# Norms, gate and routing woven into the mixing periods, slots by row scatters through DRAM, VectorE taking over GpSimd's large passes

## The chip, the cores and the metric

The kernel runs on one core of a Trainium2 chip. The metric is the device time of one execution in microseconds (us), lower being better; it is the median of three runs. The engines are PE (TensorE), DVE (VectorE), ACT (ScalarE), POOL (GpSimd) and SP (SyncE, which here only issues transfers); each works through its own list of instructions in order, and semaphores order them against each other.

## The reference

4096 tokens of 256 numbers (4 sequences of 1024) go through a residual sum of two branches that share one normalised input. The first is an RWKV block, the second a mixture of 8 experts with two chosen per token:

```python
xn = layernorm(x)
h  = layernorm(xn) * g1 + b1;  hh = h shifted by one token
k, v, r = (h*mk + hh*(1-mk)) @ Wk.T, (... mv ...) @ Wv.T, (... mr ...) @ Wr.T
p = max(-1e38, tm_first + k);  a/b from exp(-1e38 - p), exp(tm_first + k - p) and v
x1 = xn + sigmoid(r) * (a/b) @ Wo.T
h  = layernorm(x1) * g2 + b2;  hh = h shifted by one token
kk = (h*cmk + hh*(1-cmk)) @ Wkey.T            # 1024 wide
x2 = x1 + sigmoid((... cmr ...) @ Wcr.T) * (silu(kk) @ Wval.T)
gains, experts = top-2 of xn @ gate.T, each with a jitter-masked softmax
ffn = sum over the 2 experts of gain * (silu(xn @ w1.T) * (xn @ w3.T)) @ w2.T
out = x + x2 + ffn
```

## The kernel before

**Tiling.** The tokens lie in 8 blocks of 512 (4 tiles of 128 partitions). Products of the mixing part run in three passes of rounded 32-bit halves: each factor is split into a high part (written by ACT) and a low part (value minus high part), and PE adds high·high, low·high and high·low, 512 columns at a time (L1271, L1305, L1317). Expert weights are split into 16-bit halves in the same way.

**Norm stage.** A loop over the 8 blocks loads x, takes mean and variance on DVE (L826, L831), the inverse root on POOL (L507, L510), normalises on DVE (L838), stores the result to `xn_scratch` in DRAM, and computes the gate's logits (PE L1218, L1232; ACT L647, L651). ACT and POOL split the mixing weights beside it (L640, L520).

**Periods.** `periods` runs steps -1 to 9. In a steady step p three blocks are in work: block p+1 in its first half (layernorm, key, value and receptance products, weighting), block p in its second half (output product, residual L1057, second layernorm, mixes) and block p-1 in the wide product (eight key products through silu into eight value products). Beside them expert p is prepared: its weights lie in the single buffer `stage`; ACT squares them (L724), PE sums the squares (L1388), DVE takes the maximum and a power of two as scale (L1121 to L1137), ACT writes the 16-bit high halves `ehi` (L702), DVE the low halves `elo` (L1036), SP stores both to `ew_scratch` (L464, L466) and only then loads the next expert into `stage` (L469), since `elo` reads it last (`w_lo`). POOL makes the large differences and sums of a period: `dif` (L539), the low halves (L544), the output sum (L566) and `av*rb` (L588).

**Routing.** In step -1 DVE does the whole top-2 choice, the gains and the slot arithmetic alone, one operation at a time, each waiting for the one before it (L877 to L948). In step 0 the token and gain of every slot come from one-hot products: DVE (L956 to L964) and POOL (L532) build one-hot matrices, PE multiplies them (`permute`, L1257), DVE reads the tables (L972 to L977).

**Expert loop.** 71 tiles of 128 slots: POOL gathers rows of `xn_scratch` (L606), PE multiplies (L1433 to L1453), POOL adds the rows to `out` in DRAM (L615). The first expert weights are loaded from `ew_scratch` near the end of the periods (L475).

Of the kernel before, what the change touches and what calls it, by code (L numbers as in the profile page):

```python
# [5 lines left out]
ALU = mybir.AluOpType  # L30
# [33 lines left out]
XS = 1024.0  # L64

# [5 lines left out]
N_CONST = 17  # L71
R_EXP = (12, 24)
R_PICKS = 28
# [3 lines left out]
AT = {MK: 0, MR: 0, MV: 1, CMK: 2, CMR: 2}  # L77


def build(nc, x, vecs, gate, wmix, wexp, out):  # L80
    ctx = ExitStack()
    with ctx:
# [15 lines left out]
        def S(name):  # L98
            return ctx.enter_context(nc.semaphore(name))

# [6 lines left out]


        id32 = tensor("id32", [P, P], F32)
        id16 = tensor("id16", [P, P], F16)  # L110
        ones = tensor("ones", [P, NJ * E], F32)
        ones16 = tensor("ones16", [P, P], BF16)
        lane = tensor("lane", [P, P], F32)
# [3 lines left out]
        tfp = tensor("tfp", [P, HC], F32)  # L117
        gw = tensor("gw", [P, HC, E], F32)
        halfneg = tensor("halfneg", [P, BJ], F32)
        spare = tensor("spare", [P, 1], F32)  # L120
        slot_from = tensor("slot_from", [P, NT], I32)
# [3 lines left out]
        tile_off = tensor("tile_off", [P, NT], I32)  # L125
        unx = tensor("unx", [P, NT], F32)
        uny = tensor("uny", [P, NT], F32)
        unscale = tensor("unscale", [P, E, 3], F32)
# [10 lines left out]
        late = place[0]  # L139
        chi = [tensor(f"chi{u}", [P, HC, BT], F32R) for u in range(2)]  # L140
        clo = [tensor(f"clo{u}", [P, HC, BT], F32R) for u in range(2)]
# [5 lines left out]
        early = place[0]  # L147
        stage = tensor("stage", [P, 3, EW // 3], F32)
        stage_b_at = place[0]
        squares_at = place[0]  # L150
        ehi = tensor("ehi", [P, 3, EW // 3], F16)
        squares = tensor_at("squares", [P, 3, 4, H], BF16, squares_at)
# [7 lines left out]
        h2t = [tensor(f"h2t{u}", [P, HC, BT + 1], F32) for u in range(2)]  # L160
# [3 lines left out]
        mixf = [tensor(f"mixf{n}", [P, HC, BT], F32) for n in ("_kr", "_v", "_c")]  # L164
        av = tensor("av", [P, HC, BT], F32)
        stats = [tensor(f"stats{k}", [P, BJ, 6], F32) for k in range(2)]
        mv = [tensor(f"mv{k}", [P, BJ, 2], F32) for k in range(2)]
        rstd = [tensor(f"rstd{k}", [P, BJ], F32) for k in range(2)]
        big = tensor("big", [P, 3], F32)
        pw2 = tensor("pw2", [P, 3], F32)  # L170
        pwi = tensor("pwi", [P, 3], F32)
        scl = tensor("scl", [P, 3], F32)
        whi_at = place[0]
# [4 lines left out]

        RING = 4
        place[0] = late  # L180
        x0 = [tensor(f"x0_{v}", [P, BJ, H], F32) for v in range(RING)]
        xq = [tensor(f"xq{v}", [P, BJ, H], F32) for v in range(RING)]
        before = tensor("before", [P, P], F32)
        down = tensor("down", [P, NJ, E], F32)
        logit = tensor("logit", [P, NJ, E], F32)
        assert place[0] <= early


        HG = 4
        NX = NT + 1  # L190
        place[0] = late + 3 * 4 * HC * BT
        onelo = [[tensor(f"onelo{u}{k}", [P, HG, P], F32R) for k in range(TOPK)] for u in range(2)]
        onehi = [[tensor(f"onehi{u}{k}", [P, HG, NX], F32) for k in range(TOPK)] for u in range(2)]
        hirow = [[tensor(f"hirow{u}{k}", [P, HG, 3, NX], F32R) for k in range(TOPK)] for u in range(2)]
        assert place[0] <= early

# [12 lines left out]

        at = late  # L210
        routes = {}

        def rt(name, shape, dt=F32):
            nonlocal at
            routes[name], at = sb("rt_" + name, shape, dt, at)
            return routes[name]
# [3 lines left out]
        ew_d = nc.dram_tensor("ew_scratch", (E * P, 2 * EW), F16, kind="Internal").ap()  # L220

        def block_rows(d, b):

            return d[bass.ds(b * BT, BT), :].rearrange("(j p) n -> p j n", p=P)


        class Signal:

# [11 lines left out]

        passed = Signal("passed")
        const_ld, const_ok = D("const_ld"), Signal("const_ok")

        n_ld = [D(f"n_ld{v}") for v in range(RING)]
        n_stats, n_mv, n_eps, n_rstd = Signal("n_stats"), Signal("n_mv"), Signal("n_eps"), Signal("n_rstd")
        n_xn = Signal("n_xn", 2)
        n_st = [D(f"n_st{v}", 1) for v in range(RING)]
        n_tp = Signal("n_tp", 4)
        n_xt = Signal("n_xt", 2)
        n_lg = Signal("n_lg", 2)  # L250
        n_logit = Signal("n_logit", 2)

        r_dve, r_act, r_pe = Signal("r_dve"), Signal("r_act"), Signal("r_pe")

        r_one = Signal("r_one")
        r_hot = Signal("r_hot")
        r_part = Signal("r_part")
        r_perm = Signal("r_perm", 2)
        r_slots = Signal("r_slots")
        r_ready = Signal("r_ready")  # L260
# [61 lines left out]
        def periods(eng, step):  # L322


            for p in (-1, 0, 1):
                step(p // 2, p % 2)
# [1188 lines left out]
```

## Time and profile before

| | us |
|---|---|
| median of the runs | 900.24 (899.18 to 901.68) |
| the profiled execution | 899.66 |
| its span | 897.9 |
| until the eighth of 8 norm blocks is stored and xn read back | about 57 |
| until the steady periods (first period from 184.9) | 184.9 |
| six steady periods, to 485.0 | 300.1 |
| to the expert loop's first product (547.6) | 62.6 |
| expert loop | 350.3 |

The profile is one execution on the chip. Its span is 1.8 us shorter than the time measured for it, and that time is 0.6 us under the median. Over the span PE is busy 82%, DVE 64%, POOL 46%, ACT 43%. A row of the timeline gives start, duration, engine, line and operation, what is written from what (partitions x elements) and, in brackets, how long the engine was idle before it and what ended that. SPq is SP's queue; its rows are the issues of transfers.

### The profile page before, as it was taken

The numbers are of one execution on the slowest core, as the hardware profiler recorded it, in microseconds if no ns is written. First come the engines' busy times: TensorE is split into PE (matmuls) and PEld (weight loads), VectorE is DVE, ScalarE is ACT, GpSimd is POOL, SyncE is SP. The second block draws the span as 40 slices with busy tenths as digits, with TensorE's granted clock in tenths as the row PEclk, the third lists the DMA queues.
The fourth block names the chain that finished last, engine by engine and source line by source line (L and its number), as shares of the span: only waits on it lengthen the run. The fifth ranks groups of instructions, "written<-read, shape, count | busy, mean of one in ns | idle before, by whom it ended". The sixth has DMA issues, their size and how long they took to land. (4 is left out here: it accounts for less than half of the span.)

```text
span 897.9 us, 13931 instructions
## 1 busy us (share of the span) xinstructions
PE 735.7 (82%) x4022; PEld 542.9 (60%) x4023; DVE 575.9 (64%) x943; ACT 389.8 (43%) x599; POOL 414.9 (46%) x308
## 2 busy tenths in 40 slices
PE   3945246479888888889798898999999999999990
PEld 3944244367666666666576675666666666666560
DVE  5958897987879899898889664333333333333330
ACT  2313004247473746647475632444444444444340
POOL 3622275545343534445371321455555555555532
PEclk9956756789999999999999999999999999999996
DMA  9431000040412305050404188533333333333331
GB/s 327 171 128 70 1 1 23 0 164 1 166 46 84 128 9 196 5 187 23 166 23 140 48 337 308 124 60 59 54 56 56 56 59 58 58 58 48 57 42 23
DMA packets 41410, 81.34 MB, mean 91 GB/s; under 512 B 3904, under 2 KB 33600, under 8 KB 40096
## 3 DMA queue, kind: packets, MB, share of 16 engines
q1 hardware_dynamic: 27744, 62.28, 19.2%
q0 software_dynamic: 13632, 18.62, 12.7%
q8 instruction: 19, 0.31, 0.1%
q14 instruction: 15, 0.12, 0.0%
HBM read 50.48 MB, written 30.41 MB: 90 GB/s over the span
## 5 line engine op out<-in xcount | busy, mean ns | idle before, releaser
L615 POOL DMA_INDIRECT out<-yb,slot_to x71 | 112.5, 1584 | 144.2 <-issue 110.2
L1181 DVE SCALAR_TENSOR_TENSOR hh<-ps,gsc,sa 128x512 f32<-128x512 f32 x71 | 53.3, 751 | 154.0 <-ACT sa L773 154.0
L1433 PE MATMUL ps<-ew,xthi 128*128 x568 | 145.8, 379 | 2.0 <-SPq L475 1.7
L773 ACT ACTIVATE sa<-ps,unx 128x512 f32<-128x512 f32 x71 | 48.8, 688 | 148.7 <-PE ps L1433 148.7
L1453 PE MATMUL ps<-ew,hthi 128*128 x568 | 97.2, 273 | 3.0 <-DVE htlo L1188 3.0
L606 POOL DMA_INDIRECT xg<-xn_scratch,slot_from x71 | 70.9, 999 | 46.6 <-PE ps L1280 29.0
L1433 PEld LDWEIGHTS ps<-ew,xthi 128*128 128x128 f16 x568 | 55.6, 98 | 53.4 <-issue 2.4
L1305 PE MATMUL ps<-skhi,whi 128*128 128x512 f32 x128 | 54.4, 425 | 39.9 <-DVE sklo L1027 39.9
L1433 PE MATMUL ps<-ew,xtlo 128*128 x284 | 84.5, 379 | 0.0
L1188 DVE TENSOR_TENSOR htlo<-ps,hthi 128x512 f16<-128x512 f32 x71 | 49.1, 692 | 50.6 <-ACT hthi L780 50.6
L544 POOL TENSOR_TENSOR clo<-mixf_c,chi 128x1024 fp32r<-128x1024 f32 x16 | 39.5, 2470 | 86.0 <-ACT chi L682 83.8
L1453 PE MATMUL ps<-ew,htlo 128*128 x284 | 77.4, 273 | 0.0
L1271 PE MATMUL ps<-chi,whi 128*128 128x512 f32 x160 | 65.7, 411 | 3.7 <-POOL clo L544 1.9
L1271 PE MATMUL ps<-clo,whi 128*128 128x512 f32 x160 | 63.7, 398 | 0.0
L1271 PE MATMUL ps<-chi,wlo 128*128 128x512 f32 x160 | 63.7, 398 | 0.0
L1453 PEld LDWEIGHTS ps<-ew,hthi 128*128 128x128 f16 x568 | 55.4, 98 | 11.7 <-issue 4.0
L1271 PE MATMUL ps<-fhi,whi 128*128 128x512 f32 x96 | 41.6, 434 | 23.4 <-DVE flo L991 13.6
L1305 PEld LDWEIGHTS ps<-skhi,whi 128*128 128x128 f32 x128 | 24.2, 189 | 55.6 <-DVE sklo L1027 49.6
L693 ACT ACTIVATE skhi<-ps 128x512 fp32r<-128x512 f32 x64 | 38.1, 595 | 43.2 <-PE ps L1271 43.2
L507 POOL TENSOR_SCALAR rstd<-mv 128x4 f32<-128x4 f32 x24 | 7.3, 304 | 105.3 <-DVE mv L831 105.3
L786 ACT ACTIVATE yb<-ps,uny 128x256 f32<-128x256 f32 x71 | 33.7, 475 | 46.5 <-PE ps L1453 46.5
L1305 PE MATMUL ps<-skhi,wlo 128*128 128x512 f32 x128 | 51.4, 401 | 0.0
(185 smaller groups left out, 1779.0 us busy)
## 6 DMA issues: line engine op xcount, KB each, us to landing
stage<-wexp_in SPq DMA_DIRECT2D x8, 1536.0 KB, 10.2
ew<-ew_scratch SPq DMA_DIRECT2D x16, 768.0 KB, 9.1
ew_scratch<-ehi SPq DMA_DIRECT2D x8, 768.0 KB, 3.3
ew_scratch<-elo SPq DMA_DIRECT2D x8, 768.0 KB, 5.4
x<-x_in SPq DMA_DIRECT2D x8, 512.0 KB, 8.1
xn_scratch<-xq SPq DMA_DIRECT2D x8, 512.0 KB, 5.4
xx<-x_in SPq DMA_DIRECT2D x8, 512.0 KB, 3.3
xn<-xn_scratch SPq DMA_DIRECT2D x8, 512.0 KB, 3.8
```

Of the source, the lines that this page charges most:

```text
L544: pool.tensor_tensor(dst[:], mixf[AT[m]][:], hi[:].bitcast(F32), ALU.subtract).then_inc(*m_low[m].one)
L606: pool.indirect_dma_start(out=xg[i % XR][:], out_offset=None, in_=xn_d, in_offset=rows_of(slot_from, i)).then_inc(*e_g[i % XR].one)
L615: pool.indirect_dma_start(out=out, out_offset=rows_of(slot_to, i), in_=yb[i % YR][:], in_offset=None, compute_op=ALU.add).then_inc(*e_add.one)
L693: act.activation(skhi[q % 3][:], ps[:, 6 + q % 2, :], ACT.Silu)
L773: act.activation(sa[u][:], ps[:, 3 - 2 * u, :], ACT.Silu, scale=unx[:, bass.ds(i, 1)]).then_inc(*e_sa.one)
L786: act.activation(yb[v][:], ps[:, 7, 0:H], ACT.Copy, scale=uny[:, bass.ds(i, 1)]).then_inc(*e_y.one)
L1181: dve.scalar_tensor_tensor(hh[u][:], ps[:, 4 - 2 * u, :], gsc[:, bass.ds(i, 1)], sa[u][:], ALU.mult, ALU.mult).then_inc(*e_h.one)
L1188: dve.tensor_tensor(htlo[u][:], ps[:, HT[u], :], hthi[u][:], ALU.subtract).then_inc(*e_htlo.one)
L1271: last = pe.matmul(ps[:, bank, :], ww[:, a:a + P], t[:, c, :], start=(c == 0 and i == 0), stop=(c == HC - 1 and i == 2))
L1305: last = pe.matmul(ps[:, m, :], ww[:, a:a + P], t[q % 3][:], start=(q == 0 and i == 0), stop=(q == KQ - 1 and i == 2))
L1433: last = pe.matmul(ps[:, bank, :], t[u][:, c * P:(c + 1) * P], ew[:, bass.ds(off + (part + w + c * F), F)], start=(c == 0 and n == 0), sto ...
L1453: last = pe.matmul(ps[:, 7, 0:H], t[u][:, k * P:(k + 1) * P], ew[:, bass.ds(off + (part + W2 + k * H), H)], start=(k == 0 and n == 0), sto ...
```

## The change

It rewrites the order of the first 550 us as straight-line code.

- **Prologue.** The norm stage loop and the steps -1 and 0 are gone; the first two blocks' mixing work is written in between the norms of the 8 blocks. The first layernorm of the mixing part works on an already normalised block, whose variance follows from the first norm (`second_root`, POOL), so that it is a scale alone and runs on ACT (`first_norm`); the second one's normalisation moves to ACT too (`second_norm`). The gate's weights become the stationary factor, with a turn back (`gate_out`, `logits`). The low halves of the mixing weights move from POOL to DVE.
- **Periods 1 to 9.** DVE does what POOL did: `shifted`, all `low`s, `summed`, `av*rb`. ACT does `deltas`. POOL keeps the roots. The experts' preparation is one period later: period p prepares expert p-1, and its squares stand second on ACT's list of the period.
- **Routing.** Its parts stand one by one in periods 1 to 5. In place of one-hot products POOL scatters 64 x 128 rows of 512 bytes, whose first 8 bytes are token and gain, to `slot_scratch` in DRAM (`put_slots`, 24, 24 and 16 in periods 4, 5 and 6). An ACT-issued transfer of 9088 pieces of 8 bytes blanks these first 8 bytes in the prologue, and another reads them back at the end of period 7 (`tabs`); `route_rows` in period 8 uses them.
- The expert loop is unchanged but for where the weights lie (`home`) and six experts loaded early in place of five.

The core of the diff:

```diff
-            with dve.Fori(0, NB // RING) as s:
-                norm_spread(RING * s, s, 0)
...
+            def first_norm(b):
...
+                act.wait_ge(*a_r1.at(R1_AT[b]))
+                need(act, m_tp[1], b - 1)
+                for j in range(BJ):
+                    last = act.activation(hn[:, j, :], xn[b % 2][:, j, :], ACT.Copy, scale=r1[:, b * BJ + j:b * BJ + j + 1])
+                last.then_inc(*m_hn[0].one)
+            act.dma_start(slot_d[:, 0:2].rearrange("(t p) c -> p t c", p=P),
+                          blank[:].rearrange("p (t c) -> p t c", c=2)).then_inc(*r_zero.one)
+            for p in range(1, NB + 2):
+                n, a, c, e = p + 1, p, p - 1, p - 1
+                if there(n):
+                    first_norm(n)
+                if there(e):
+                    expert_squares(e)
+                if there(c):
+                    gates(c)
...
+                if p == NB - 1:
+                    act.wait_ge(*r_sc.at(TOPK * NJ))
+                    act.dma_start(tabs[:], slot_d[:, 0:2].rearrange("(t p) c -> p t c", p=P)).then_inc(*r_tab.one)
+            def expert_squares(e):
+
+                act.wait_ge(*w_ld.at(e + 1))
+                need(act, w_st, 2 * e)
-                    sp.wait_ge(*w_lo.at(p + 1))
...
+                if there(p - 1):
+                    e = p - 1
+                    sp.wait_ge(*w_lo.at(e + 1))
...
+                    if e + 1 < E:
+                        sp.dma_start(stage_flat, wexp[(e + 1) * P:(e + 2) * P, :]).then_inc(*w_ld.one)
-                pool.tensor_tensor(xx[u][:], xx[u][:], xn[u][:], ALU.add).then_inc(*m_acc.one)
...
-                pool.tensor_tensor(av[:], av[:], rb[:], ALU.mult).then_inc(*m_wkv.one)
+            def put_slots(i):
+
+                pool.indirect_dma_start(out=slot_d, out_offset=rows_of(slot, i), in_=pay[:, 2 * i:2 * i + ROW],
+                                        in_offset=None).then_inc(*r_sc.one)
+            PUT = 24
+            for p in range(1, NB):
+                mix_root(p)
...
+                for i in range((p - 4) * PUT, min((p - 3) * PUT, TOPK * NJ)) if p >= 4 else ():
+                    put_slots(i)
-            def hot(g):
-
...
+                dve.wait_ge(*r_tab.at(1))
+                done(dve.tensor_copy(slot_gain[:], tabs[:, :, 1]))
```

Two places of the engines' lists. On ACT, around the squares of the expert weights (L724 before, L666 after), in the middle of a steady period, before:

```order
L682 ACTIVATE fhi_109<-mixf_kr 128x1024 [waits m_mix5,m_r]
L671 REGISTER_ALU
L673 ACTIVATE h2t_106<-ps,vec 128x512 [waits m_tp2]
L673 ACTIVATE h2t_106<-ps,vec 128x512
L691 REGISTER_ALU
L693 ACTIVATE skhi_89<-ps 128x512 [waits m_val,m_kk]
L695 ACTIVATE skf_86<-ps 128x512 [waits m_sklo]
L722 REGISTER_ALU
L723 ISA [waits w_ld]
L724 ACTIVATE squares<-stage 128x3072 [waits w_st]
```

`w_ld` is the arrival of the stage load. After, at the head of a period, from the end of the one before it:

```order
L673 ACTIVATE ehi<-stage,scl 128x1024
L599 ACTIVATE chi_117<-mixf_vc 128x1024 [waits m_mix8,m_kk]
L572 ACTIVATE hn<-xn_139,r_80 128x256 [waits m_tp2,a_r1,m_ldn1]
L572 ACTIVATE hn<-xn_139,r_80 128x256 x3
L666 ACTIVATE squares<-stage 128x3072 [waits w_st,w_ld]
L651 ACTIVATE tc<-ps 128x1024 [waits m_u,m_cr]
L590 ACTIVATE ht_142<-ps,vec 128x512 [waits m_tp1]
L590 ACTIVATE ht_142<-ps,vec 128x512
L594 ACTIVATE ht_142<-ht_141 128x2
L658 ACTIVATE skhi_125<-ps 128x512 [waits m_val,m_kk]
L660 ACTIVATE skf_123<-ps 128x512 [waits m_sklo]
```

The squares stood behind fourteen operations of the period, and stand behind one now, with the tanh `tc`, the turned block `ht` and all silus behind them.

On DVE, at the end of a period and the start of the next, where `elo` frees `stage`, before:

```order
L1036 SCALAR_TENSOR_TENSOR elo<-stage,scl,ehi 128x1024 [waits w_hi]
L985 SCALAR_TENSOR_TENSOR mixf_c<-dif,vec,h2t_107 128x512 [waits m_dif2,m_low9]
L985 SCALAR_TENSOR_TENSOR mixf_c<-dif,vec,h2t_107 128x512
L1152 SCALAR_TENSOR_TENSOR av<-e_99,av 128x1024 [waits m_tr,m_wkv]
L1027 TENSOR_TENSOR sklo_92<-skf_87,skhi_89 128x512 [waits m_val,m_sk]
L1156 TENSOR_TENSOR flo_112<-av,fhi_110 128x1024 [waits m_rwhi]
L1036 SCALAR_TENSOR_TENSOR elo<-stage,scl,ehi 128x1024 [waits w_hi] x2
```

and after:

```order
L1115 TENSOR_TENSOR sklo_128<-skf_123,skhi_125 128x512 [waits m_sk]
L1064 TENSOR_TENSOR flo_149<-av,fhi_147 128x1024 [waits m_rwhi]
L1143 SCALAR_TENSOR_TENSOR elo<-stage,scl,ehi 128x1024 [waits w_hi]
L1115 TENSOR_TENSOR sklo_129<-skf_124,skhi_126 128x512 [waits m_sk]
L1011 TENSOR_TENSOR clo_119<-mixf_vc,chi_117 128x1024 [waits m_high8]
L1143 SCALAR_TENSOR_TENSOR elo<-stage,scl,ehi 128x1024 [waits w_hi] x2
L1103 SCALAR_TENSOR_TENSOR uu<-tc,ps 128x1024 [waits m_utp,m_val,m_tc]
L1078 TENSOR_TENSOR xn_138<-ps,xn_138 128x1024 [waits m_hn1,m_wo]
```

The last two `elo` still end the period's list, but a low half that POOL made before (`clo`, L1011) stands ahead of them.

## Rows read from the trace of the kernel before

**Rows 1.** Busy time of each engine, by stretch of the span.
Columns: stretch, length, busy us (instructions) of PE, PEld, DVE, ACT, POOL, granted PE clock, DMA share, GB/s.

```profile
0.00:184.90 184.90, 99.62 (x428) 88.12 (x429) 149.60 (x294) 43.88 (x49) 84.08 (x88) 0.72 0.27 96
184.90:485.00 300.10, 255.24 (x1216) 199.74 (x1216) 258.34 (x353) 179.93 (x223) 136.60 (x73) 0.98 0.24 85
485.00:547.70 62.70, 54.95 (x255) 42.95 (x253) 42.68 (x89) 29.18 (x45) 17.56 (x12) 1.00 0.63 236
547.70:897.90 350.20, 325.89 (x2126) 212.09 (x2125) 125.30 (x211) 136.82 (x282) 176.62 (x136) 0.98 0.36 67
```

**Rows 2.** Timeline, where period 1 and the experts' products start.

```profile
177.75 0.55 PE L1317 MATMUL ps<-whi,fhi 128*128 128x256 f32 x1 [3.66 <-DVE flo L1156]
...
547.57 0.60 PE L1433 MATMUL ps<-ew,xthi 128*128 x2 [1.74 <-SPq L475]
```

**Rows 3.** Waits of PE, 338.1 to 387.7: total us, times, longest.

```profile
PE ps L1305 <- DVE sklo L1027: 6.1, 4, 1.8
```

**Rows 4.** Timeline of DVE and POOL at the end of a steady period.

```profile
379.07 1.23 DVE L1156 TENSOR_TENSOR flo<-av,fhi 128x1024 fp32r<-128x1024 f32 x1 [0.52 <-ACT fhi L754]
380.21 4.62 DVE L1036 SCALAR_TENSOR_TENSOR elo<-stage,scl,ehi 128x1024 f16<-128x1024 f32 x2
...
381.17 2.58 POOL L544 TENSOR_TENSOR clo<-mixf_c,chi 128x1024 fp32r<-128x1024 f32 x1 [8.74 <-ACT chi L682]
```

**Rows 5.** Groups of DVE, 184.9 to 485.0: busy us, mean ns, idle before.

```profile
L1036 DVE SCALAR_TENSOR_TENSOR elo<-stage,scl,ehi 128x1024 f16<-128x1024 f32 x18 | 35.4, 1994 | 0.0
...
L1131 DVE TENSOR_SCALAR pw<-pw 128x3 int32<-128x3 int32 x6 | 13.9, 2325 | 0.2
...
L1134 DVE TENSOR_SCALAR pwi<-pw 128x3 f32<-128x3 f32 x6 | 1.0, 170 | 0.2
```

**Rows 6.** Timeline of POOL and DVE in the norm stage.

```profile
34.31 6.72 POOL L520 TENSOR_TENSOR wlo<-stage,whi 128x3072 fp32r<-128x3072 f32 x1
...
34.48 14.03 DVE L838 TENSOR_SCALAR xq<-x,mv,rstd 128x256 f32<-128x256 f32 x4 [0.41 <-POOL rstd L510]
...
56.53 1.40 DVE L826 BATCH_NORM_STATS2 stats<-xn 128x6 f32<-128x256 f32 x4 [7.95 <-DMA xn<-xn_scratch]
58.09 0.38 DVE L831 BATCH_NORM_AGGREGATE mv<-stats 128x2 f32<-128x6 f32 x4 [0.16 <-DVE stats L826]
60.12 1.38 DVE L838 TENSOR_SCALAR hn<-xn,mv,rstd 128x256 f32<-128x256 f32 x4 [1.65 <-POOL rstd L510]
```

**Rows 7.** Stage: SP's issues, the page's landing time, ACT's squares.

```profile
335.43 0.37 SPq L464 DMA_DIRECT2D ew_scratch<-ehi  x1
...
336.55 0.99 SPq L469 DMA_DIRECT2D stage<-wexp_in  x1
...
stage<-wexp_in SPq DMA_DIRECT2D x8, 1536.0 KB, 10.2
...
354.56 2.77 ACT L724 ACTIVATE squares<-stage 128x3072 bf16<-128x3072 f32 x1
```

**Rows 8.** Timeline of PE, two products of 512 columns in a row.

```profile
388.19 0.39 PE L1271 MATMUL ps<-chi,whi 128*128 128x512 f32 x1
388.42 0.39 PE L1271 MATMUL ps<-clo,whi 128*128 128x512 f32 x1
```

**Rows 9.** Timeline of PE after an idle stretch: slow at first, then quick.

```profile
97.41 0.55 PE L1317 MATMUL ps<-whi,fhi 128*128 128x256 f32 x1 [7.30 <-DVE flo L1156]
...
102.24 0.28 PE L1317 MATMUL ps<-wlo,fhi 128*128 128x256 f32 x1
```

**Rows 10.** The page's DMA queues: packets, MB, share of 16 engines' span.

```profile
q1 hardware_dynamic: 27744, 62.28, 19.2%
```

**Rows 11.** Timeline of POOL's indirect transfers.

```profile
519.48 0.97 POOL L606 DMA_INDIRECT xg<-xn_scratch,slot_from  x1 [0.30 <-issue]
...
577.70 1.59 POOL L615 DMA_INDIRECT out<-yb,slot_to  x1 [1.81 <-issue]
579.59 0.99 POOL L606 DMA_INDIRECT xg<-xn_scratch,slot_from  x1 [0.30 <-issue]
```

More of the change, by code:

```diff
@@ L397, in _ @@
-            load_chunk(1)
-            sp.wait_ge(*zeros.at(1))
-            sp.dma_start(out[T:T + P, :], hn[:, 0, :]).then_inc(*o_zero.one)
-            def norm_io(g, v, last):
-                sp.wait_ge(*n_xn.at(g + 1))
-                alone(sp)
-                sp.dma_start(block_rows(xn_d, g), xq[v][:]).then_inc(*n_st[v].one)
-                if not last:
-                    sp.dma_start(x0[v][:], block_rows(x, g + RING)).then_inc(*n_ld[v].one)
-            with sp.Fori(0, NB // RING - 1) as s:
-                for v in range(RING):
-                    norm_io(RING * s + v, v, False)
@@ L671, in turned, with second_norm @@
+            def second_norm(b):
+                act.wait_ge(*m_shift.at(b + 1))
+                if there(b + 1):
+                    act.wait_ge(*m_tp[0].at(b + 2))
+                for j in range(BJ):
+                    last = act.activation(hn[:, j, :], xn[b % 2][:, j, :], ACT.Identity, scale=rstd[:, j:j + 1],
+                                          bias=nmr[:, j:j + 1])
+                last.then_inc(*m_hn[1].one)
+            def turned(k, t, b, g, bb):
+                u = b % 2
                 act.wait_ge(*m_tp[k].at(b + 1))
@@ new lines, in deltas, with weightings @@
+            def deltas(b):
+                act.wait_ge(*m_k.at(b + 1))
+                need(act, m_rw, b)
+                for c in range(HC):
+                    last = act.activation(e2[:, c, :], ps[:, 4 + c, :], ACT.Relu, scale=-1.0, bias=ntfp[:, c:c + 1])
+                last.then_inc(*m_e.one)
+            def weightings(b):
+                act.wait_ge(*m_e.at(b + 1))
+                need(act, m_wkv, b)
+                act.activation(rb[:], e2[:], ACT.Exp)
+                act.activation(e2[:], e2[:], ACT.Exp, scale=-1.0).then_inc(*m_exp.one)
@@ new lines, in expert_high @@
+            def expert_high(e, k):
+                if k == 0:
+                    act.wait_ge(*w_scl.at(e + 1))
+                act.activation(ehi[:, k, :], stage[:, k, :], ACT.Copy, scale=scl[:, k:k + 1]).then_inc(*w_hi.one)
+            first_norm(0)
+            weights_high(0)
+            turned(0, ht, 0, LG1, LB1)
+            norm_turned(0)
+            high_k(0)
+            gate_out(0)
+            norm_turned(1)
+            high_v(0)
+            weights_high(1)
+            logits(0)
@@ L909, in route_bases @@
[L909 to L914 removed]
+                dve.wait_ge(*r_cnt.at(1))
@@ L993, in scales, with expert_low @@
+            def expert_low(e, k):
+                dve.wait_ge(*w_hi.at(3 * e + k + 1))
+                last = dve.scalar_tensor_tensor(elo[:, k, :], stage[:, k, :], scl[:, k:k + 1], ehi[:, k, :],
+                                                ALU.mult, ALU.subtract)
+                if k == 2:
+                    last.then_inc(*w_lo.one)
             def scales(e):
@@ L1176, in hidden_dve @@
+                if p == NB:
+                    scales(E - 1)
             def hidden_dve(i, v):
@@ new lines, in keys, with values @@
+            def keys(c, q):
+                if q == 0:
+                    pe.wait_ge(*m_low[CMK].at(c + 1))
+                    pe.wait_ge(*m_tc.at(c + 1))
+                if q >= 2:
+                    pe.wait_ge(*m_sk.at(KQ * c + q - 1))
+                product(6 + q % 2, WKEY, KEY, q, chi[0], clo[0]).then_inc(*m_kk.one)
+            def values(c, q):
+                if q == 0:
+                    need(pe, m_x2, c)
+                pe.wait_ge(*m_sklo.at(KQ * c + q + 1))
+                for m in range(HC):
+                    a = WVAL + q * H + m * P
+                    for i, (ww, t) in enumerate(((whi, skhi), (whi, sklo), (wlo, skhi))):
+                        last = pe.matmul(ps[:, m, :], ww[:, a:a + P], t[q % 3][:],
+                                         start=(q == 0 and i == 0), stop=(q == KQ - 1 and i == 2))
+                last.then_inc(*m_val.one)
@@ new lines, in expert_sums @@
+            def expert_sums(e):
+                pe.wait_ge(*w_sq.at(e + 1))
+                need(pe, m_tr, min(e + 2, NB))
+                for k in range(3):
+                    for q in range(4):
+                        last = pe.matmul(ps[:, 4 + k // 2, (k % 2) * H:(k % 2 + 1) * H], ones16[:],
+                                         squares[:, k, q, :], start=q == 0, stop=q == 3)
+                last.then_inc(*w_sum.one)
+            norm_turn(0)
+            first_turn(0)
+            norm_gate(0)
```

1522 lines of the change are left out of this document (809 added, 713 removed).

## The prediction, made before the changed kernel ran

> **What bounds the kernel now.** I read the busy times by stretch first [rows 1]. The expert loop, 547.7 to 897.9, has PE busy 325.9 of 350.2 at a granted clock of 0.98; the change leaves its instructions alone, so I carry its 350.2 over. All that can move lies ahead of 547.6. There the first 184.9 are the poor part: PE busy 99.6, DVE 149.6, clock 0.72. No engine is full there: DVE works through norms, then the routing, then one-hots, and the mixing work waits its turn. Period 1 of the mixing starts at 177.75 [rows 2]. Then six steady periods take 300.1, 50.0 each, with PE busy 42.5 and DVE 42.9 of them, and the last stretch takes 62.7.
>
> In a steady period PE's waits name `sklo`, DVE's low half of the keys, 6.1 us of them [rows 3]: DVE is behind. Why it is behind shows in its durations. A pass of 128x1024 takes 1.23, yet the two `elo` passes after it take 4.62 for the pair, while POOL makes a 128x1024 low half in 2.58 [rows 4]. Over six periods the 18 `elo` take 35.4 in place of 18 x 1.2 = 22, and the six three-element operations of L1131 take 13.9, in place of the 0.17 each of L1134 [rows 5]: 13 + 13 = 26, 4.4 a period, from two groups alone. With the mixes and normalises I take 9 us a period of stretch beside POOL's large passes. The harshest case: four normalises of 1.38 took 14.03 beside POOL's 6.72 passes [rows 6]. The steady period is thus DVE's, stretched by POOL, with PE close behind.
>
> **The change, part by part: a steady period.** *PE*: the products left are 40.6 us at the 0.233 pitch of a 512-column product [rows 8]: 156 such products 36.4, three blocks turned 3.0, the experts' sums 1.3. *DVE*: 42.9, less 9 of stretch (POOL keeps three tiny passes), less a normalise and a spread of the first layernorm (1.4 + 1.9 [rows 6]), less the second normalise 1.4 and the deltas 1.4, plus eight passes of POOL's at 1.2 [rows 4]: 37.4. *ACT*: 179.9 / 6 = 30.0, plus two normalisations and the deltas, by the 2.77 for 3072 columns [rows 7] about 1.0 to 1.9 each: 35. So by work alone PE becomes the bound, and with some waits the period would be 42.5 to 43.
>
> But the experts' weights have one buffer. Before, SP issued two stores and the next `stage` load at 335.4 to 336.6, it landed 10.2 later, and the squares that read it ran at 354.56, some 18 us after the issue [rows 7]: hidden. Now the last `elo` still ends a period, the squares stand second in the next period's list on ACT, and the tanh, the turned block and all silus stand behind them. I walk one cycle, t = 0 where the squares start. PE has done the period's output and gate products and turns (2.8 + 2.8 + 1.0 + 1.0 = 7.6) and waits. Squares 2.7; then PE's other 33.0 us, 2 lost at half clock, 2 for waits on keys: PE ends at 39.7. The last key's silus are done about 2.0 before that; `ehi` 1.0, the last high half 1.0, its low half 1.2, two `elo` 2.4: stage is free at 43. SP's two stores take 1.1 of issue, the load 10.2 [rows 7]: **54.4**. So the period is bound by a ring that PE is in for only part: 54.5, with PE idle some 10 us. That it idles costs clock too: after an idle of 7.30, products stayed at the slower pitch, 0.21 for 256 columns, from 97.41 to 102.24 [rows 9]; that is the 1.2 GHz level against 2.4. Some 4 of the 33 us therefore run at half speed. Six stages of this kind are 4.5 us longer each than today's 50.0.
>
> The load's landing may be quicker, as the `xn` and `xx` loads no longer meet it; between 6.7 (1.57 MB at the 236 GB/s of the busiest stretch in [rows 1]) and 10.2, I take 10.2, as its two stores still precede it.
>
> **The prologue.** DVE's work up to period 1: eight spreads of 1.85 (14.8), eight normalises of 1.4 (11), the low halves of the weights 7.4 (6656 columns at 1.2 per 1024 with starts), block 0 and 1's first halves 27.4 and block 0's second half 10.6 in passes of 0.7 to 1.4: 71.2. It starts at 9, since `gw` is now queued behind 2.1 MB of loads: 80. POOL's stretching passes are gone. ACT and DVE hand each block to each other many times, and PE is in between; I add 20 for that: period 1 starts at 100, with 90 to 110 as bounds, against 177.75. The routing operations, 42 of them that stood alone, now fall into the DVE's idle time of the periods.
>
> **Sum.** Period 1: no stores ahead of its load and the first top-2 choice in it, 47. Periods 2 to 6: 5 x 54.5 = 272.5, and 3.6 for the routing pieces that don't fit their gap (bases, experts). Period 7 lacks a key, value and receptance product of a next block (8.4) and a turn (1.0): 45.1. Period 8: the last load lands 15.5 after its start (54.4 - 39.7 = 14.7, and 0.8 as PE's shorter list ends earlier against `elo`); from there squares 2.7, sums 2.6, keys and values 22.4, and on DVE between the keys the slot tables 1.4, scales of experts 2 to 6 at 1.1 each 5.4, expert 7's 2.6: 37.1. So the first expert product comes at 100 + 47 + 276.1 + 45.1 + 52.6 = 520.8; before it was 547.6 [rows 2]. With the loop 871.0; the profiled execution has 1.8 outside its span: **872.8**, against 899.66 for it and a median of 900.24.
>
> That is a gain of 27 where the head gains 78: 51 are given back in the periods.
>
> **Operations that the trace does not show.** *The two transfers in pieces of 8 bytes* (9088 pieces, 568 per DMA engine). No row has such pieces. SP's queue took 19.2% of 16 x 897.9 for 27744 packets of 2.2 KB [rows 10], 99 ns each: 568 x 0.099 = 56. If time goes by bytes, 4. The reading one is issued at the end of period 7 and wanted some 35 us later; the blanking one needs to be done by period 4, unless ACT is held while it is issued. I take them as hidden, that is under 35 each: 8 bytes are nearer to the low end, but only bytes' share of the 99 is sure to go. Nothing gained, up to 81 lost. The Trainium skill, "DMA: Bandwidth & Descriptors", Why small descriptors are slow (HBM only), gives a few cycles and 32 bytes of metadata per descriptor as the fixed cost; an estimate from its 32 bytes, 9088 x 40 = 0.36 MB, is 1.5 us for each transfer, hidden. No row here shows it.
> *The 64 row scatters.* The gathers follow each other after 0.97 + 0.30 = 1.27, an add and the gather after 579.59 - 577.70 = 1.89 [rows 11]. 24 x 1.27 = 30 or 24 x 1.89 = 45, both under the period: hidden. They delay POOL's root of the next period only above some 2.7 each. If DVE's passes hold them as POOL's hold DVE's (4.62 against 2.4 [rows 4]), 3.6: 24 x 0.9 = 22 in each of two periods. The Trainium skill, "DMA: Bandwidth & Descriptors", SWDGE vs HWDGE vs iDMA, speaks against the change here: the rings that GpSimd fills for such transfers are memory from which DVE can lock it out. By that the 3.6 would hold and the time be 917. The trace has the stretch in the other direction only.
>
> **Rivals.** *The stage load is hidden after all* (the last `elo` comes far earlier than in my walk, and the load lands in 6.7): the period falls to 43 to 48. At 48, 5 x 6.5 and some 5 in periods 1 and 8 less: 835; at 43 throughout, 795. For it: PE has 7.6 us of other work ahead of the squares. Against: the ring's sum is of measured rows, and its 11.3 after `elo` exceed them. 14%.
> *DVE or ACT late in another place*, period 57 to 59 or period 1 at 115: 890 to 897. 6%. *No difference*: 5%.
> *Slower*: the 8-byte pieces. If ACT is held for the whole blanking and the reading isn't hidden, the loss is D + (D - 35) with D = 568 pieces' time; it eats the 27 from D = 31, 55 ns a piece. At 99 ns, with 2 for the landing, it is 81: 954. For it: the mean packet is 99 ns, the pieces are single elements. Against: that mean carries 2.2 KB. If only the reading is late, 23: 896. Together with the scatters at 3.6 (917): 13%.
>
> **How the numbers follow.** Forecast, 855 to 890, 62%, the walk's bounds (head by 10, five periods by 1 to 3 each): 872.8. Rivals 14, 6, 5 and 13%. A measurement here can tell 0.3%, 2.7 us. Faster: 62 + 14 + 6 = 82%. The range leaves out the lower half of the first rival and most of the slower one: 835 to 905.
>
> **What would show it.** Right: period 1's output product near 100; periods of 54 to 55; in each, PE waiting some 10 us for ACT's squares or for `stage`, granted clock half for some us after; `elo` at 1.2 each. Wrong: a period of 43 to 50, or PE waiting for anything else; a scatter pitch over 2.7 with the second layernorm's roots late; ACT standing still in the prologue where the blanking is issued; `tabs` landing over 35 us after its issue.

## The result and the profile after

The changed kernel takes 896.84 us (median, 894.29 to 899.93) against 901.62 for the kernel before in the same measurement: a ratio of 0.995, interval 0.9935 to 0.9964. It is faster, by 4.8 us or half a per cent, where 27 were forecast. The profiled execution took 896.87, its span is 894.9.

Busy time by stretch, the same view as [rows 1], cut where period 1's output product starts (103.9), where the last expert's weights are squared (486.7) and where the experts' first product starts (543.6):

```profile
0.00:103.90 103.90, 59.81 (x249) 36.48 (x250) 69.00 (x145) 48.68 (x67) 29.73 (x58) 0.89 0.57 126
103.90:486.70 382.80, 303.30 (x1398) 244.88 (x1398) 261.04 (x403) 226.56 (x317) 94.78 (x92) 0.89 0.30 99
486.70:543.60 56.90, 30.79 (x121) 23.63 (x121) 24.67 (x68) 16.22 (x23) 5.84 (x6) 0.71 0.57 220
543.60:894.90 351.30, 327.92 (x2126) 213.85 (x2126) 125.25 (x211) 136.81 (x282) 176.84 (x136) 0.97 0.36 60
```

Period 1 starts at 103.9 in place of 177.75: 74 gained. The last row is the loop, 351.3 against 350.2 in [rows 1]. So 70 of the 74 were lost again between them, and the waits of PE say where (us in total, times, longest; whole span):

```profile
PE ps L1495 <- ACT squares L666: 63.4, 8, 11.3
PE ps L1606 <- SPq L407: 18.6, 1, 18.6
PE ps L1485 <- DVE sklo L1115: 15.6, 9, 2.8
```

The first row answers to nothing in [rows 3]: PE waits eight times for the squares of the expert weights. `sklo`, which cost 6.1 us in one period before [rows 3], costs 15.6 in all. The second row is one wait of 18.6 us, before the experts' first product; L407 is SP's signal `e_here`, which tells PE that an expert's weights are there.

The periods' ring, in the timelines of ACT and SP (ACT's bracket is its idle time before):

```profile
321.11 1.70 ACT L572 ACTIVATE hn<-xn,r 128x256 f32<-128x256 f32 x4
335.59 2.76 ACT L666 ACTIVATE squares<-stage 128x3072 bf16<-128x3072 f32 x1 [12.79 <-DMA stage<-wexp_in]
338.26 1.01 ACT L651 ACTIVATE tc<-ps 128x1024 f32<-128x1024 f32 x1
...
390.39 2.76 ACT L666 ACTIVATE squares<-stage 128x3072 bf16<-128x3072 f32 x1 [11.85 <-DMA stage<-wexp_in]
```

```profile
324.89 0.33 SPq L392 DMA_DIRECT2D ew_scratch<-ehi  x1
325.27 0.43 SPq L394 DMA_DIRECT2D ew_scratch<-elo  x1
325.74 0.92 SPq L397 DMA_DIRECT2D stage<-wexp_in  x1
```

From one squares to the next 54.8 us, and 12.79 of them ACT stands still for the load that SP issued at 325.74; the profile's page puts its landing at 9.8. This is the ring of the forecast (54.4), where [rows 7] had 18 us between issue and squares.

The handoff to the experts, SP's timeline and PE's first product:

```profile
509.16 7.27 SPq L361 DMA_DIRECT2D ew<-ew_scratch  x12
520.02 0.32 SPq L392 DMA_DIRECT2D ew_scratch<-ehi  x1
520.38 0.43 SPq L394 DMA_DIRECT2D ew_scratch<-elo  x1
540.84 2.02 SPq L361 DMA_DIRECT2D ew<-ew_scratch  x4
542.90 0.48 SPq L371 DMA_DIRECT2D out<-xx  x1
```

```profile
543.59 1.88 PE L1606 MATMUL ps<-ew,xthi 128*128 x4 [18.56 <-SPq L407]
```

SP issues the loads of six experts at 509.2, when the slot tables are done, 9.4 MB of them. The last expert's two stores, issued at 520.0 behind these, land 19.0 and 20.4 us later. That these loads are what holds them, a later experiment shows. SP waits for the stores until 540.8, then issues the loads of experts 6 and 7 and block 7's output, and only then comes to its loop that tells PE of expert 0. VectorE had finished the last scales at 522.5:

```profile
522.30 0.23 DVE L1164 TENSOR_TENSOR uny<-uny,slot_gain 128x71 f32<-128x71 f32 x1
```

### The profile page after: what moved, and what is told of

It is laid out like the page before. It is cut to its first block and busy times, and to the rows that moved or that the text cites. A ratio compares the mean times of both kernels' runs of the same rounds, so it can differ in the third digit from the quotient of the medians.

```text
span 894.9 us, 13094 instructions
## 1 busy us (share of the span) xinstructions
PE 721.8 (81%) x3892; PEld 518.8 (58%) x3893; DVE 480.0 (54%) x827; ACT 428.3 (48%) x688; POOL 307.2 (34%) x292
## 3 DMA queue, kind: packets, MB, share of 16 engines
q1 hardware_dynamic: 26688, 61.23, 19.8%
## 5 line engine op out<-in xcount | busy, mean ns | idle before, releaser
L1606 PE MATMUL ps<-ew,xthi 128*128 x568 | 147.6, 383 | 18.6 <-SPq L407 18.6
L1606 PEld LDWEIGHTS ps<-ew,xthi 128*128 128x128 f16 x568 | 56.0, 99 | 70.9 <-issue 20.5
L477 POOL DMA_INDIRECT slot_scratch<-pay,slot x64 | 82.7, 1292 | 22.7 <-issue 19.2
L461 POOL TENSOR_SCALAR rstd<-mv 128x4 f32<-128x4 f32 x8 | 1.9, 233 | 231.0 <-DVE mv L1089 231.0
L1495 PE MATMUL ps<-squares,ones 128*128 128x256 bf16 x96 | 21.9, 419 | 63.4 <-ACT squares L666 63.4
L1394 PE MATMUL ps<-chi,whi 128*128 128x512 f32 x160 | 68.2, 426 | 2.5 <-ACT skf L660 2.5
L1485 PE MATMUL ps<-skhi,whi 128*128 128x512 f32 x128 | 54.4, 425 | 15.6 <-DVE sklo L1115 15.6
L666 ACT ACTIVATE squares<-stage 128x3072 bf16<-128x3072 f32 x8 | 22.1, 2760 | 92.5 <-DMA stage<-wexp_in 92.5
L1394 PE MATMUL ps<-clo,whi 128*128 128x512 f32 x160 | 65.8, 411 | 0.0
L1394 PE MATMUL ps<-chi,wlo 128*128 128x512 f32 x160 | 65.5, 410 | 0.0
L1115 DVE TENSOR_TENSOR sklo<-skf,skhi 128x512 fp32r<-128x512 f32 x64 | 43.8, 686 | 34.6 <-ACT skf L660 34.6
```

Of the source, the lines that this page charges most:

```text
L477: pool.indirect_dma_start(out=slot_d, out_offset=rows_of(slot, i), in_=pay[:, 2 * i:2 * i + ROW], in_offset=None).then_inc(*r_sc.one)
L1115: dve.tensor_tensor(sklo[q % 3][:], skf[q % 2][:], skhi[q % 3][:].bitcast(F32), ALU.subtract).then_inc(*m_sklo.one)
L1394: last = pe.matmul(ps[:, bank, :], ww[:, a:a + P], t[:, c, :], start=(c == 0 and i == 0), stop=(c == HC - 1 and i == 2))
L1485: last = pe.matmul(ps[:, m, :], ww[:, a:a + P], t[q % 3][:], start=(q == 0 and i == 0), stop=(q == KQ - 1 and i == 2))
L1606: last = pe.matmul(ps[:, bank, :], t[u][:, c * P:(c + 1) * P], ew[:, bass.ds(off + (part + w + c * F), F)], start=(c == 0 and n == 0), sto ...
```

## The experiments

The theory after this reading: two losses, one in the periods (the squares' place at the head of ACT's list), one in the handoff (the order of SP's list). The rivals are in the expectations. Ratios are to the kernel before, measured on the same chip beside each: it took 902.75 beside the first four, 898.75 beside the next four and 899.93 beside the last one. Between kernels of different groups a microsecond or three therefore means nothing.

**SP tells PE earlier.** In place of one signal loop at the end:

```diff
+            for e in range(EARLY):
+                sp.wait_ge(*e_w[e].at(2))
+                sp.sem_inc(e_here.sem, 1)
             sp.wait_ge(*w_st.at(2 * E))
             for e in range(EARLY, E):
                 load_expert(e)
             mix_io(NB + 1)
-            for e in range(E):
+            for e in range(EARLY, E):
```

> The changed kernel, with SP telling PE of the arrival of the first six experts' weights right behind their loads, and not behind the last expert's stores, the loads of experts 6 and 7 and the output store. Theory (the order of SP's list is what holds the first expert product at 543.6): the weights of expert 0 land some 10 us after their issue at 509, VectorE's last scales are ready at 522.5, so the first product starts at 525 to 529, the 18.6 us wait of PE falls under 3, and the time goes from 897 to 878 to 882. Rival (the transport of the twelve loads, 9.4 MB, is what PE waits for): the first product starts at 540 or later and the time stays within 3 us of 897.

Measured 893.13 (889.59 to 894.16), ratio 0.9879 (0.983 to 0.9928). PE's first product:

```profile
528.75 1.89 PE L1609 MATMUL ps<-ew,xthi 128*128 x4 [0.48 <-SPq L402]
```

It came where the theory had it, 15 us sooner, with a wait of 0.48; the time, expected at 878 to 882, did not follow. SP's issue of the output store and GpSimd's first add show why:

```profile
546.05 0.48 SPq L371 DMA_DIRECT2D out<-xx  x1
...
556.82 1.63 POOL L517 DMA_INDIRECT out<-yb,slot_to  x1 [22.92 <-DMA out<-xx]
```

The adds go to `out` in DRAM, where block 7's output must lie first, and that store stood behind the same wait of SP. The next gathers stand behind the add on GpSimd's list, so PE then waited 7.6 at 562.15 for the rows of a tile (`xg`). Removing the first of two gates moved the wait from PE to GpSimd, and so to a later tile of PE's. The rival, that the transport itself holds PE, is out: expert 0's weights were there by 528.

**The squares at another place.** On ACT `expert_squares` moves behind key 3, on PE `expert_sums` behind value product 1, on DVE the maximum and scale behind MV's low half:

```diff
-                if there(e):
-                    expert_squares(e)
                 if there(c):
                     gates(c)
...
                     key(c, 2)
                     key(c, 3)
+                if there(e):
+                    expert_squares(e)
...
```

> The changed kernel, with the squares of the expert weights behind key 3 in ScalarE's period, the sums behind value product 1 in TensorE's and the maximum and scale behind the low half of MV in VectorE's; nothing else. Theory (the wait for the stage load at the head of ScalarE's list sets the period): PE's waits for squares, 63.4 us in all, fall under 8, the period goes from 54.3 to 43 to 46, the time to 825 to 845. Rival (another chain stands right behind it, the last elo or the keys): the period stays at 50 or more and the time at 870 or more.

Measured 853.51 (853.11 to 858.57), ratio 0.9472 (0.9419 to 0.9524): 43 under the changed kernel. ACT no longer waits for the load at all, here in the two periods that answer to the ones above:

```profile
323.26 2.79 ACT L666 ACTIVATE squares<-stage 128x3072 bf16<-128x3072 f32 x1
...
375.13 2.78 ACT L666 ACTIVATE squares<-stage 128x3072 bf16<-128x3072 f32 x1
```

and PE's waits by total now begin with

```profile
PE ps L1484 <- DVE sklo L1115: 23.9, 11, 2.9
PE ps L1494 <- ACT squares L666: 21.2, 8, 3.0
PE ps L1605 <- SPq L407: 17.4, 2, 17.2
```

The 63.4 fell by 42.2, about the gain. The size was over-hoped: each of the eight still waits some 2.7, since PE reaches the sums before ACT has squared, `sklo` rose from 15.6 to 23.9, and the five periods from 162.8 to 410.0 take 49.4 each, not 43 to 46. The handoff's 17 is untouched. The moves on three engines went together here; ACT's alone is moved in the experiment after the next.

**A short load.** Experts 1 to 7 bring 256 of 3072 columns; the order is the changed kernel's.

```diff
-sp.dma_start(stage_flat, wexp[(e + 1) * P:(e + 2) * P, :])
+sp.dma_start(stage_flat[:, 0:256], wexp[(e + 1) * P:(e + 2) * P, 0:256])
```

> The changed kernel in its own order, but the stage loads of experts 1 to 7 bring only the first 256 of 3072 columns (the rest keeps expert 0's values, so seven experts compute with wrong weights; all instructions still run). Theory (the landing time of the load is the cost, not the place of the squares as such): ScalarE's waits for it fall from 12 to 14 us each to 4 to 6, the period from 54.3 to 46 to 48, the time to 845 to 855. Rival (the stores ahead or ScalarE's order itself): the period stays above 51.

Measured 862.13 in one run, 7 above my range. ACT's waits, 11.9 to 14.4 before, fell to 7.8 to 9.5, as in

```profile
265.53 2.76 ACT L666 ACTIVATE squares<-stage 128x3072 bf16<-128x3072 f32 x1 [7.86 <-DMA stage<-wexp_in]
```

and the distance of the squares, from the second to the seventh, from 53.6 to 55.0 down to 47.9 to 51.4. So the landing time is a good part of the cost, but not all of the wait is the load's own bytes: some 8 us remain with a twelfth of them. For the seventh squares it is 4.9 from the load's issue (408.60) to them (413.53), half of what it was; the rest of their wait of 9.5 lies ahead of the issue, in the low half and the two `elo` that come after ACT has gone idle. I had put the two together at 4 to 6.

**The same place in the kernel before.** There, the squares move from behind key 4 to the head of ACT's period, and nothing else.

```diff
+                if there(p):
+                    act.wait_ge(*w_ld.at(p + 1))
+                    act.wait_ge(*w_st.at(2 * p))
+                    act.activation(squares[:, :, :, :].rearrange("p k q n -> p (k q n)"), stage_flat,
+                                   ACT.Square).then_inc(*w_sq.one)
                 if there(p - 1):
                     act.wait_ge(*m_cr.at(p))
```

> The kernel before, with one move: ScalarE squares the expert weights first in the period, as the changed kernel does, and no longer behind key 4. Theory (the place of the squares on ScalarE's list is by itself a loss, in either kernel): the load lands 10 us after its issue at the period's end while the tanh, the keys and the turned blocks wait, the steady period goes from 49.6 to 56 to 59 and the time to 945 to 965. Rival (VectorE's slack hides it in the kernel before): the time stays under 915.

Measured 968.87 in one run, 66 above the kernel before beside it and 4 above my range. PE's longest item of waits, of which the kernel before had 1.7:

```profile
PE ps L1271 <- ACT tc L713: 81.9, 7, 13.7
```

Its periods are 57.4 to 61.2, where the kernel before had 47.6 to 52.1. Here ACT's place on the list is a loss by itself, with no other move. Why it costs more than in the changed kernel was not separated; that GpSimd's passes lengthen the rest of the ring is a guess.

**SP's whole order.** Block 7's output store first, then the six signals, then the wait.

```diff
+            mix_io(NB + 1)
+            for e in range(EARLY):
+                sp.wait_ge(*e_w[e].at(2))
+                sp.sem_inc(e_here.sem, 1)
             sp.wait_ge(*w_st.at(2 * E))
             for e in range(EARLY, E):
                 load_expert(e)
-            mix_io(NB + 1)
...
```

> The changed kernel with SP's last steps in another order only: the output store of block 7 first, then the arrival of the first six experts' weights told to PE, and only then the wait for the last expert's stores and the loads of experts 6 and 7. In the run before, telling PE early alone brought the first expert product from 543.6 to 528.8 but the time only to 893, and GpSimd's first add started at 556.8 behind the output store that still stood behind those stores. Theory (two things hang on SP's order, PE's first product and, by the output store, the adds): first product at 526 to 530, first add at 537 to 542, PE has no wait of more than 3 us between the first three tiles and their adds, time 878 to 883. Rival (the adds wait for the 9.4 MB of weight loads ahead of the store in any order): first add still at 550 or later, time above 889.

Measured 885.35 (883.25 to 885.52), ratio 0.9833 (0.9779 to 0.9888), 2 above my range. The first two adds:

```profile
545.48 1.63 POOL L517 DMA_INDIRECT out<-yb,slot_to  x1 [10.75 <-ACT yb L817]
554.21 1.60 POOL L517 DMA_INDIRECT out<-yb,slot_to  x1 [5.78 <-ACT yb L817]
```

The add waits for its tile (`yb`) and not for the store: the second gate is open, though by little, as the store issued at 527.95 still took 15.8 to land, until 543.8. I had the add at 537 to 542, too early: in the changed kernel too it comes 15.4 after the first product (543.59, 559.02). A third, smaller loss shows between the two adds, 8.7 us where 4.7 is the pace; from the first product (528.54) to the end it takes 354.9, against 351.3.

**The loads ahead of the tables.** Only expert 5's place in memory overlaps the slot tables; the loads of the others drop the wait.

```diff
-                    sp.wait_ge(*r_slots.at(1))
-                    for e in range(EARLY):
+                    for e in range(EARLY - 1):
                         load_expert(e)
...
+            sp.wait_ge(*r_slots.at(1))
+            load_expert(EARLY - 1)
             mix_io(NB + 1)
...
```

> As the run before it, and the weight loads of experts 0 to 4 no longer wait for the slot tables (only expert 5's place in memory overlaps them). Theory: the 7.7 MB move from 509 to 528 into 480 to 500, where the queue is idle but for one stage load, so the output store lands 3 to 5 us after its issue at 526 and the last expert's stores no longer land 20 us late; first add at 532 to 536, time 874 to 880, 2 to 6 below the run before it. Rival: the loads delay the last stage load, whose squares then come later than 486.7, and the time is above that of the run before it.

Measured 879.25 (877.46 to 880.23), ratio 0.9766 (0.9711 to 0.982): 17.6 under the changed kernel and 6 under the run before it. The last expert's stores now land 3.5 and 5.8 after their issue, in place of 19.1 and 20.5 in the run before: that they stood behind the 9.4 MB was what held them. The output store takes 6.1. The last squares are at 489.7, but they were at 489.1 in the run before too, so the loads did not delay them. The second add now follows at the loop's pace:

```profile
544.02 1.63 POOL L518 DMA_INDIRECT out<-yb,slot_to  x1 [8.69 <-ACT yb L818]
548.71 1.60 POOL L518 DMA_INDIRECT out<-yb,slot_to  x1 [1.75 <-DMA out<-yb,slot_to]
```

and from first product (529.05) to end it takes 349.3. The first add was again expected too early.

**Both mended.** Once with the squares behind key 2 and the sums behind the second turn, once with the places of the second experiment.

> The changed kernel with both: SP's order and early loads as in the run before it, and the squares behind key 2 in ScalarE's period with the sums behind the second turn in TensorE's and the maximum and scale behind MV's low half in VectorE's. Theory (two separate losses that add up, 41 of the squares' place and 17 to 22 of SP's order): periods of 45 to 50, time 829 to 838. Rival (the shorter periods leave no room for the loads before the expert loop, so the second gain is gone): 845 to 853.

Measured 839.11 (838.12 to 839.65), ratio 0.9323 (0.9272 to 0.9374). The two gains add: 43 + 18 from 897 is 836. The 3 us over are within what two groups of runs differ by. PE's waits have a new item, though, and the five periods from the second on take 50.4 each where the second experiment had 49.4:

```profile
PE ps L1398 <- DVE big L1127: 13.1, 6, 2.7
```

The key product overwrites the banks in which the sums lie, and so waits for the maximum.

> As e7_both_mended, but with the squares, sums, maximum and scale at the places of e2_squares_late (squares behind key 3, sums behind value product 1, ahead of the second turn). In e7 PE waited 13.1 us for the maximum and the periods were 50 to 53, against 47 to 51 in e2. Theory (the sums must end one PE block ahead of the key product, which waits for the maximum): that wait falls under 2, the periods are those of e2, the first expert product comes at 481 to 485 and the time is 832 to 836. Rival (the weight loads of experts 0 to 4, not the place of the sums, cost e7 those microseconds): the time stays at 838 to 840.

Measured 837.55 (836.0 to 839.19), ratio 0.9306 (0.9274 to 0.9338). The wait for `big` is gone from the list, but the waits for squares are back (21.4 in place of 5.7), and the two kernels are within each other's intervals: the choice of place trades one wait for the other. The five periods from the second on are 6.6 shorter in all than with key 2, but from the seventh residual to the first product it takes 5.5 longer. Both expectations for this run were missed, 837.55 lies between them. The first product, expected at 481 to 485:

```profile
486.42 1.89 PE L1609 MATMUL ps<-ew,xthi 128*128 x4 [1.45 <-SPq L404]
```

Either version is 7% faster than the kernel before, and 6% faster than the changed one.

**Passes back on GpSimd.** On the base of the second experiment, the output sum, `av*rb` and the low halves of MR and CMR go back to GpSimd in periods 1 to 7, with the scatters between them:

```diff
+                puts(6)
+                pool.tensor_tensor(xx[p % 2][:], xx[p % 2][:], xn[p % 2][:], ALU.add).then_inc(*m_acc.one)
+                if p + 1 < NB:
+                    low_pool(MR, p + 1, flo[0], fhi[0])
...
+                    pool.tensor_tensor(av[:], av[:], rb[:], ALU.mult).then_inc(*m_wkv.one)
+                low_pool(CMR, p, clo[1], chi[1])
```

> The kernel of e2_squares_late with four of the eight large passes given back to GpSimd in periods 1 to 7: the output sum, av*rb, and the low halves of MR and CMR; the row scatters stand between them. Theory (GpSimd's passes stretch VectorE's operations beside them, about 0.5 us for each us, as read from the kernel before, and take 2.4 against 1.2): VectorE's busy time per period stays within 1 us of e2's although it does four passes of 1.2 less, elo or mixes of 2 us and more show up beside them, and the time is 853 to 870. Rival (VectorE gains what it gives away): VectorE's busy time falls by 4 to 5 us a period and the time is under 850.

Measured 884.92 (883.67 to 886.96), 31 above its base. Periods 2 and 3, where no scatters run, first of the base, then of this kernel (columns as in the first view):

```profile
162.82:213.44 50.62, 42.64 (x206) 34.32 (x205) 41.59 (x66) 34.52 (x48) 1.66 (x4) 0.97 0.28 94
213.44:260.47 47.03, 42.38 (x208) 34.27 (x207) 41.09 (x67) 34.55 (x48) 1.66 (x4) 0.96 0.30 101
```

```profile
165.50:219.43 53.93, 44.31 (x201) 35.31 (x200) 39.06 (x61) 34.51 (x48) 12.38 (x8) 0.91 0.28 95
219.43:269.93 50.50, 42.85 (x207) 34.86 (x206) 38.68 (x63) 34.54 (x48) 12.70 (x8) 0.97 0.26 90
```

DVE gave away four passes, 4.9 us a period, and its busy time fell by 2.5: half came back as longer operations, nearly all of it in two groups of mixes (1.0 in place of 0.75 each), 0.22 us for each of GpSimd's added 10.9. The other half was a real relief, and yet the period grew by 3.4: DVE now stands idle for GpSimd's slower low halves, 2.4 to 2.9 in place of 1.2, here 9.4 us in the two periods.

```profile
L1025 DVE SCALAR_TENSOR_TENSOR mixf_vc<-dif,vec,h2t 128x512 f32<-128x512 f32 x8 | 7.7, 1001 | 9.4 <-POOL clo L509 9.3
```

So neither expectation held whole: the time is beyond both ranges. Periods 4 to 6 grew by more, 4.7, 9.7 and 7.0: there the scatters stand ahead of `mix_root`, which in period 5 starts 9.6 after the residual where the base has 3.2. How much of the 31 is theirs was not separated.

## Why the forecast was wrong

**The start: right.** Period 1 starts at 103.9, forecast 100, bounds 90 to 110.

**The periods: right, in mechanism and size.** The walk gave 54.5 per period; the residuals from 162.4 to 434.6 stand 54.4 apart. The waits are those that it named: PE waits for the squares nearly 9 us on average in the seven periods that follow a store. The sums behind the wait ran slowly (421 ns each, 273 before). In period 7, after an idle of 9.84, the granted clock was 0.50 from 447.0 to 449.4, the 1.2 GHz level, and 1.00 from 450.4; in periods 3 and 8 full pace was back after some 5 us. The granted clock of the whole stretch is 0.89 where the six steady periods before had 0.98 [rows 1].

**That the last squares came out right is in part luck.** They began at 486.7; the forecast's 468.2 + 15.5 was 483.7. The start was 3.9 late. Period 1 took 54.4 (from output product to output product) where I had 47. Against that, the five periods took 272.2 where I had 276.1, and from period 7's output product (430.54) to the last squares it was 56.1 where I had 60.6. In period 1 ACT waited 10.60 for `xn`, whose load SP issued at 104.33, right behind the 1.5 MB of the stage load. It took 7.8 to land, and 3.7 to 4.0 in the later periods. So the stage load most likely reached period 1 as well, by way of SP's queue, which the forecast did not count.

**The handoff: this step failed.** From the last squares the sum went squares, sums, keys, tables, scales: 37.1, first product at 520.8. VectorE did keep to it, 522.5 - 486.7 = 35.8. But I took the first product to follow VectorE's scales, and did not walk SP's list behind the tables: six experts' loads, two stores queued behind them, a wait for these stores, two more loads, an output store, and only then the signal. The change had put the first loads behind the slot tables (`r_slots`), for which the kernel before does not make them wait. And where the kernel before has waited for all the experts' stores ahead of its first loads, the preparation one period later leaves the last two stores behind them. The forecast put SP's list at nothing, without a reason. That term was 56.9 in place of 37.1: of the 24.0 us by which 896.84 exceeds 872.8 it holds 19.8, the later squares 3.0 and the loop 1.1. The experiments show it: with SP's order mended and the loads freed the time is 879.25, 6.5 from the forecast. There the last squares came 6.0 later than forecast (489.7), and it was 39.4 to the first product in place of 37.1: DVE was done after 34.9, and 4.4 lie between its last scale (524.6) and the product (529.05), where block 7's last steps and the split of the first tile stand, which the sum left out. The loop and the median of the runs give 1 back each.

The time measured is also the number of two of the forecast's rivals, 890 to 897 for an engine late in another place and 896 for a late reading of the tables. Neither of them happened: the periods are 54.4 in the mean, period 1 started at 103.9, and the tables landed at 476.2 and were wanted at 507.8. That a number was named says nothing here.

**The hidden operations: right.** The blanking transfer took 18.7 and reading back 6.9, both under the 35 allowed. ACT was held for the issue alone (0.39). Neither bound of the prediction came out: 33 and 12 ns a piece are far from the packet's 99, and the 1.5 us estimated for a transfer was too little by a factor of 5 to 12. Its 4 us for time by bytes does not follow from its rows either (56 x 8 / 2245 is 0.2), and the D from which the gain would be eaten is 27 and not 31, as a negative wait counts as none. The scatters took a median of 0.97 and a mean of 1.29, plus 0.3 of gap, up to 3.90 in one; POOL reached each root with time to spare (7.96 idle before it in period 5). A pitch of 1.6 is far from the 3.6 that would have cost 44 us. The limit of 2.7 was itself too high: 24 scatters fill a period of 54.5 at 2.27. The slower rivals both fell.

The prediction also says that the trace has GpSimd holding VectorE and not the reverse. It has both: GpSimd's output sum took 2.40 at its shortest and 4.29 in the period from 338.1, beside VectorE's passes (the rows are in the last section).

**What the ring cost, as a rival.** The forecast gave 14% to a hidden load at 795 to 835. The kernels with the squares elsewhere show what it would have been: with the handoff mended 837.55, so the period without the ring is 47 to 52 from the second on, and the 43 of that rival was too good. Its condition was half met there: the load was hidden, yet `sklo` and the squares still held PE.

## What to carry to other kernels

When a change moves a step, walk every in-order list behind the place where it lands, the list that only issues transfers too: what stands behind a wait there is late, even a one-line signal. What reads a single buffer's next load belongs where that load's landing time has passed, not at the head of the next period. And when one gate is opened and the time stays, look for who waits for the same list next; here a store stood behind the signal.

## What the runs showed of the hardware

Pieces of 8 bytes hold the DMA engines and move next to nothing. In the changed kernel 9088 pieces were written from 48.2 on (18.7 us, 33 ns for each of an engine's 568). The DMA rows from 48 to 70 read, for 0.55 us each:

```profile
DMA  0599977798999999999999999999999999510000
GB/s 0 138 270 346 204 14 14 13 39 4 8 6 6 5 5 4 3 7 5 5 14 13 12 35 88 60 64 107 131 140 216 249 263 322 209 34 0 0 0 0
```

For some 10 us the engines are nine tenths busy and move 3 to 14 GB/s, once 39. A store of 512 KB issued in this time, at 53.6, took 13.5 to land, where the same stores took 2.9 at the shortest. From 61 on other transfers moved again beside the pieces. Reading the pieces back took 6.9, 12 ns for each of the 568.

A small store issued behind large loads lands with them: 768 KB took 3.3 in the periods and 19.0 behind 9.4 MB, and 3.5 again once the loads were moved ahead. The rows of issues from 505 to 550 in the changed kernel:

```profile
ew_scratch<-ehi SPq DMA_DIRECT2D x1, 768.0 KB, 19.0
ew_scratch<-elo SPq DMA_DIRECT2D x1, 768.0 KB, 20.4
```

What a large pass of GpSimd does to VectorE is not a stretch in proportion: in the rows below the operation is held until the pass ends. In the kernel before:

```profile
351.94 4.29 POOL L566 TENSOR_TENSOR xx<-xx,xn 128x1024 f32<-128x1024 f32 x1 [4.09 <-DMA xx<-x_in]
352.74 1.22 DVE L991 TENSOR_TENSOR flo<-mixf_kr,fhi 128x1024 fp32r<-128x1024 f32 x1
353.99 3.45 DVE L985 SCALAR_TENSOR_TENSOR mixf_kr<-dif,vec,ht 128x512 f32<-128x512 f32 x2
...
370.05 2.39 POOL L588 TENSOR_TENSOR av<-av,rb 128x1024 f32<-128x1024 f32 x1
370.14 2.32 DVE L1131 TENSOR_SCALAR pw<-pw 128x3 int32<-128x3 int32 x1
```

The three-element operation, 0.17 at its shortest, begins 0.1 after the pass `av*rb` and ends with it, at 372.46 and 372.44. The two mixes, 1.41 where nothing stands beside them, end at 357.44, 1.2 after the pass that ends at 356.23. The low half `flo` kept its 1.22, and there it is GpSimd's pass that is 1.9 longer than its shortest. At its shortest, 2.40, it would have run from 353.83 on, when `flo` was all but over: by this estimate it was GpSimd that waited. Not all operations were held: one that reads products of PE (`e<-ps`, 358.57) took its usual 1.40 beside a pass. In the last experiment it is the same: the pair of mixes that began at 180.89, during the pass from 180.05 to 183.21, took 3.53, and the passes of 128x1024 that stayed at 1.22 had begun before a pass or stood beside none. So the price seems to depend on which of the two engines gets to work first. Why it is so, and why not for all operations, no run here shows.
